# A four-block graph network on one core: biases, normalisations and constant products moved between engines

**Profile.** The page is one execution under the profiler, slowest core; times in us unless marked ns, Lnnn a source line. Parts: engine busy times, 40 slices in busy tenths (PEclk is TensorE's granted clock), DMA queues, the critical chain, the costliest instruction groups (busy, mean ns, idle before and its releaser), DMA issues.

```text
span 1319.4 us, 15024 instructions
## 1 busy us (share of the span) xinstructions
PE 1157.8 (88%) x5730; PEld 885.9 (67%) x5730; DVE 868.7 (66%) x1535; ACT 461.9 (35%) x684; POOL 269.6 (20%) x318
## 2 busy tenths in 40 slices
PE   7987736668789998899999999999999999889884
PEld 3654523334458976898789878898779878646553
DVE  5797645545744357667777567767677567945885
ACT  1102640000014442336235443336235342215883
POOL 1376348888500001000110001000110001110001
PEclk9988767789889999899999999999999999768998
DMA  6356993222151142021120201012110321000001
GB/s 178 102 139 177 289 258 74 51 49 48 8 174 57 33 129 90 27 80 49 33 65 1 104 25 65 33 65 65 32 42 24 104 64 55 18 0 1 1 1 39
DMA packets 48554, 93.95 MB, mean 71 GB/s; under 512 B 17339, under 2 KB 17739, under 8 KB 47069
## 3 DMA queue, kind: packets, MB, share of 16 engines
q1 hardware_dynamic: 27988, 71.77, 17.4%
q0 software_dynamic: 20480, 20.99, 7.0%
HBM read 74.65 MB, written 17.91 MB: 70 GB/s over the span
## 4 chain that ended last, share of the span: by engine, by line
PE 65%; DVE 15%; POOL 10%; issue 4%; DMA 3%; ACT 3%; SPq 0%; DVEq 0%; POOLq 0%; ACTq 0%
PE ps L1532 15%; PE ps L1585 15%; PE ps L1560 8%; POOL logit_ring L609 6%; PE ps L1565 4%; PE ps L1728 4%; PE ps L1619 4%; POOL arena L603 2%; PE ps L1699 2%; DVE arena L1481 2%; DMA logits_scratch<-arena 2%; DVE arena L1480 2%; PE ps L1808 2%; PE ps L1548 2%; DVE arena L963 2%
## 5 line engine op out<-in xcount | busy, mean ns | idle before, releaser
L1532 PE MATMUL ps<-arena 125*128 125x314 f32 (+5 forms) x820 | 227.6, 463 | 14.9 <-DVE neg_max L1083 10.9
L1532 PEld LDWEIGHTS ps<-arena 125*128 125x128 f32 (+5 forms) x820 | 144.6, 190 | 87.3 <-DVE neg_max L1083 15.8
L1699 PE MATMUL ps<-arena 125*125 125x512 f32 x192 | 118.9, 713 | 65.1 <-DVE arena L1112 64.3
L593 POOL TENSOR_TENSOR var_eps<-mean_var,ln_consts 125x1 f32<-125x1 f32 x65 | 14.4, 222 | 767.1 <-DVE mean_var L1230 548.4
L603 POOL DMA_INDIRECT arena<-value_scratch,src_idx x80 | 101.7, 1272 | 97.2 <-DMA value_scratch<-arena 35.3
L609 POOL DMA_INDIRECT logit_ring<-logits_scratch,pair_idx x80 | 106.6, 1332 | 24.4 <-issue 24.4
L1619 PE MATMUL ps<-ident,arena 125*125 125x125 f32 x625 | 79.7, 281 | 12.1 <-ACT arena L899 7.6
L1619 PEld LDWEIGHTS ps<-ident,arena 125*125 125x125 f32 x625 | 74.6, 192 | 21.8 <-ACT arena L899 8.7
L1699 PEld LDWEIGHTS ps<-arena 125*125 125x125 f32 x192 | 32.5, 212 | 67.3 <-issue 66.9
L1700 PEld LDWEIGHTS ps<-arena 125*125 125x125 f32 x192 | 40.0, 208 | 54.7 <-issue 54.7
L819 ACT ACTIVATE arena<-arena,neg_max 125x628 f32<-125x628 f32 x80 | 64.7, 811 | 16.0 <-DVE neg_max L1336 16.0
(11 more groups left out here) (275 smaller groups left out, 2723.8 us busy)
## 6 DMA issues: line engine op xcount, KB each, us to landing
logits_scratch<-arena SPq DMA_DIRECT2D x5, 2187.5 KB
arena<-in_m_w SPq DMA_DIRECT2D x8, 1024.0 KB, 6.4
arena<-in_w_up SPq DMA_DIRECT2D x4, 1024.0 KB, 7.9
arena<-in_w_down SPq DMA_DIRECT2D x4, 1024.0 KB, 10.2
arena<-in_wq SPq DMA_DIRECT2D x4, 1024.0 KB, 5.1
arena<-in_wk SPq DMA_DIRECT2D x4, 1024.0 KB, 5.2
arena<-in_wv SPq DMA_DIRECT2D x4, 1024.0 KB, 5.2
arena<-in_wo SPq DMA_DIRECT2D x4, 1024.0 KB, 5.4
```

Source lines behind the costliest of these rows:

```text
L1532: last = mm(out_view[:, place:place + HALF_W], w, r[:, lo:lo + HALF_W], start=n == 0, stop=n == len(pairs) - 1 and not open_end)
L1699: mm(ps[0:TILE, 512 * j:512 * j + 512], onehot, VG[slot][:, u, :], start=False, stop=True, skip_group_check=True)
```

**Starting point.**

| | us |
|---|---|
| median of 3 runs | 1312.39 (1309.33 to 1314.87) |
| profiled execution, its own time | 1321.21 |
| its span | 1319.4 |
| PE busy | 1157.8 (88%) |
| DVE busy | 868.7 (66%) |
| ACT busy | 461.9 (35%) |
| POOL busy | 269.6 (20%) |
| mean granted clock of PE | 0.922 |

**Computes.**

```python
for block in (block0, block1, block2, block3):
    x = layernorm(x + block(x))
```

**Modification.** Every bias is added to X on DVE by one operation over all five tiles (`add_bias`), each from a row that SP broadcasts to 125 partitions shortly before (`load_bias`); PE's bias products, their loads and DVE's preparation go. Block 2's hidden bias becomes an fp32 product of a row of ones. At block 0's end one set of statistics serves both norms: POOL works out the second one's rstd from the variance of the first, ACT normalises X, and DVE makes the first layer's input from it in two operations. The end norms of blocks 1 to 3 are scaled on ACT with a shift from POOL. For layer 3, XIN is loaded earlier, and it and the bias are added ahead of the hidden split; the head constants and half of the logarithm parts go behind the statistics. The weight split of wk on ACT goes behind the first inputs, DVE's `up_low(1)` behind the norm. PE takes 101 constant 16-bit products (`keep_busy`, into PSUM that a later product overwrites) at places where it waits.

```diff
...
+    def load_bias(n):
+        if n:
+            sp.wait_ge(sig("bias_added"), n)
+        load(BIAS[:, 0, :], bias_rows[n, :].partition_broadcast(TILE), "bias")
+
+    load_bias(0)
...
+    load_bias(1)
...
+    load_bias(2)
...
         B.wait_filled(sp, ("s", i, 3, NT - 1))
+        load_bias(3 + 2 * i)
...
             B.wait_filled(sp, ("av", i, H1 - 1))
+            sp.wait_ge(sig("x1_stored"), 32)
+            node_transfer(XIN, rows_view(x1_d), "ld_x1")
...
         B.wait_filled(sp, ("m1", i, FT - 1))
         if i < LAYERS - 1:
             load_weight("wk", i + 1)
+            load_bias(4 + 2 * i)
...
-        else:
-            sp.wait_ge(sig("x1_stored"), 32)
-            node_transfer(XIN, rows_view(x1_d), "ld_x1")
...
-    powers(front, pool_chain, 2 * NT)
...
+    for t in range(NT):
+        now = slice(t, t + 1)
+        pool.wait_ge(sig("var_ready"), LAYER_NORMS + t + 1)
+        pool_chain(pool, g.tensor_tensor(vare[:, now], mv[:, t, 1:2], lnc[:, 0:1], ALU.add))
+        pool_chain(pool, g.tensor_tensor(rstd[:, now], vare[:, now], lnc[:, 1:2], ALU.pow))
+        g.tensor_scalar(shift[:, now], mv[:, t, 0:1], rstd[:, now], -1.0, ALU.mult, ALU.mult).then_inc(sig("block0_shift"), 1)
+        pool_chain(pool, g.tensor_scalar(vare[:, now], mv[:, t, 1:2], rstd[:, now], rstd[:, now], ALU.mult, ALU.mult))
+        pool_chain(pool, g.tensor_tensor(vare[:, now], vare[:, now], lnc[:, 0:1], ALU.add))
+        g.tensor_tensor(rstd2[:, now], vare[:, now], lnc[:, 1:2], ALU.pow).then_inc(sig("rstd_ready"), 1)
...
+    for n in range(3):
...
+            pool.wait_ge(sig("var_ready"), BACK_NORMS + n * NT + t + 1)
+            pool_chain(pool, g.tensor_tensor(vare[:, t:t + 1], mv[:, t, 1:2], lnc[:, 0:1], ALU.add))
+            pool_chain(pool, g.tensor_tensor(rstd[:, t:t + 1], vare[:, t:t + 1], lnc[:, 1:2], ALU.pow))
+            g.tensor_scalar(shift[:, t:t + 1], mv[:, t, 0:1], rstd[:, t:t + 1], -1.0, ALU.mult, ALU.mult
+                            ).then_inc(sig("shift_ready"), 1)
...
     weight_high("wq", 0)
-    weight_high("wk", 0)
+    for t in range(NT):
+        act.wait_ge(sig("block0_shift"), t + 1)
+        a.activation(X[:, t, :], X[:, t, :], ACT.Identity, bias=shift[:, t:t + 1], scale=rstd[:, t:t + 1]
+                     ).then_inc(sig("x1_ready"), 1)
...
     input_high(0, 1)
+    weight_high("wk", 0)
...
+    def back_norm(n, tiles, done):
...
+        for t in tiles:
+            act.wait_ge(sig("shift_ready"), n * NT + t + 1)
+            a.activation(X[:, t, :], X[:, t, :], ACT.Identity, bias=shift[:, t:t + 1], scale=rstd[:, t:t + 1]).then_inc(sig(done), 1)
+
     for t in range(NT):
+        if t % 2 == 0:
+            back_norm(0, PAIRS[t // 2], "xn_ready3")
...
+        if t % 2 == 0:
+            back_norm(1, PAIRS[t // 2], "xn_ready3")
...
-    dve.wait_ge(sig("ld_bias"), 32)
-    v.tensor_copy(BPICK.rearrange("p b n -> p (b n)"), BPICKF)
-    dve_chain(dve, v.tensor_copy(BRAWH, BRAW))
-    dve_chain(dve, v.scalar_tensor_tensor(BRAW, BRAWH, col("part_b", 0, BROWS), BRAW, ALU.mult, ALU.add))
-    dve_chain(dve, v.tensor_copy(BRAWH, BRAW))
-    v.scalar_tensor_tensor(BPARTS, BRAWH, col("part_b", 1, BROWS), BRAW, ALU.mult, ALU.add).then_inc(sig("biases_ready"), 1)
...
+    biases = Chain(sig("bias_added"))
...
+    def add_bias(n):
...
+        dve.wait_ge(sig("ld_bias"), 16 * (n + 1))
+        biases(dve, v.tensor_tensor(X, X, BIAS.to_broadcast([TILE, NT, D]), ALU.add))
...
+    dve.wait_ge(sig("ld_x"), 32)
+    add_bias(0)
     up_low(0)
-    up_low(1)
-    dve.wait_ge(sig("ld_x"), 32)
     norm(front, NT, XN, add_rows(A, "o"))
...
+    up_low(1)
...
+    add_bias(1)
...
     weight_low("wq", 0)
-    norm(front, 2 * NT, X, block0_end, done=sig("x1_ready"))
-    dve.wait_ge(sig("x1_ready"), NT)
-
-    v.memset(PT[:, :, :, NODES:W], 0.0).then_inc(sig("padding_ready"), 1)
-    dve.wait_ge(sig("padding_ready"), 1)
...
+    def end_stats(n):
...
+        block0_sum(PAIRS[n][0])
+        for t in PAIRS[n]:
+            dve_chain(dve, v.bn_stats(stats[:, t, :], X[:, t, :]))
+            v.bn_aggr(mv[:, t, :], stats[:, t, :]).then_inc(sig("var_ready"), 1)
...
+    def first_input(t):
...
+        key = ("c", 0, 1, t)
+        dve.wait_ge(sig("x1_ready"), t + 1)
+        dve.wait_ge(sig("rstd_ready"), LAYER_NORMS + t + 1)
+        B.wait_filled(dve, key)
+        v.scalar_tensor_tensor(XN[:, t, :], X[:, t, :], rstd2[:, t:t + 1], B.view(key)[:, 0:D], ALU.mult, ALU.mult
+                               ).then_inc(sig("scaled1"), 1)
+        dve.wait_ge(sig("scaled1"), t + 1)
+        B.release(key, v.tensor_tensor(XN[:, t, :], XN[:, t, :], B.view(key)[:, D:2 * D], ALU.add))
+
+    end_stats(0)
+    end_stats(1)
+    end_stats(2)
+    pads(dve, v.memset(PT[:, :, :, NODES:W], 0.0))
     mid_pads(1)
-    mid_stats(0)
     for t in range(NT):
-        if t + 1 < NT:
-            mid_stats(t + 1)
-        mid_var(0, 1, t)
-        mid_scale(0, 1, t)
-        if t >= 1:
-            mid_shift(0, 1, t - 1)
-    mid_shift(0, 1, NT - 1)
-    for t in range(NT):
-        mid_low(0, 1, t)
+        first_input(t)
+        if t >= 2:
+            mid_low(0, 1, t - 2)
+    mid_low(0, 1, NT - 2)
+    mid_low(0, 1, NT - 1)
...
         key_low(3)
+        if i == 0:
+            dve.wait_ge(sig("x1_stored"), 32)
+        add_bias(2 + 2 * i)
...
-        if i == 0:
-            dve.wait_ge(sig("x1_stored"), 32)
...
+        if i == LAYERS - 1:
+            dve.wait_ge(sig("ld_x1"), 32)
+            dve_chain(dve, v.tensor_tensor(X, X, XIN, ALU.add))
+            add_bias(3 + 2 * i)
         for f in range(FT):
...
+            if f == 0 and i < LAYERS - 1:
+                add_bias(3 + 2 * i)
...
-    make_log_counts(C2, "lc2_half")
+    v.tensor_scalar(LC, C2, 1.0, None, ALU.max).then_inc(sig("lc2_half"), 1)
...
-    for side in range(2):
...
-    dve_chain(dve, v.tensor_tensor(CONST_FG[:, 0:H3], CONST_FG[:, 0:H3], ab[0:1, :], ALU.add))
-    v.memset(ONES, 1.0).then_inc(sig("const_ready"), 1)
...
+    def back_stats(pair):
...
         for t in pair:
             dve_chain(dve, v.bn_stats(stats[:, t, :], X[:, t, :]))
             v.bn_aggr(mv[:, t, :], stats[:, t, :]).then_inc(sig("var_ready"), 1)
-        for t in pair:
-            dve.wait_ge(sig("rstd_ready"), BACK_NORMS + base + t + 1)
-            v.tensor_scalar(X[:, t, :], X[:, t, :], mv[:, t, 0:1], rstd[:, t:t + 1],
-                            ALU.subtract, ALU.mult).then_inc(sig(done), 1)
...
+    def head_constants():
...
+        for side in range(2):
+            dve_chain(dve, v.tensor_tensor(WA_PROD[0:1, :], ROWS[0:1, 0, :], AW[0:1, side, :], ALU.mult))
...
     for n, pair in enumerate(PAIRS):
-        tiles = slice(pair[0], pair[-1] + 1)
         mid_add(("m2", LAYERS - 1, n), pair)
-        dve_chain(dve, v.tensor_tensor(X[:, tiles, :], X[:, tiles, :], XIN[:, tiles, :], ALU.add))
         if n == 2:
             v.memset(HIDR[:, :, HID2:HID2 + 1], 1.0).then_inc(sig("ones_ready"), 1)
-        back_norm(0, pair, "xn_ready3")
+        back_stats(pair)
+        if n == 0:
+            v.memset(ONES, 1.0).then_inc(sig("const_ready"), 1)
+    dve_chain(dve, v.tensor_scalar(LTMP["lc2_half"], C2, 0.5, -BIG, ALU.is_lt, ALU.mult))
...
+    head_constants()
     for n, pair in enumerate(PAIRS):
...
+        dve.wait_ge(sig("xn_ready3"), pair[-1] + 1)
...
-        back_norm(NT, pair, "xn_ready3")
+        back_stats(pair)
...
-    def bias_row(out_view, bias, stop=False):
...
-        return mm(out_view, BPICK[:, bias, :], BPARTS, start=True, stop=stop)
...
-        if bias is not None:
-            for b in range(len(pair)):
-                bias_row(r.view(key)[:, 512 * b:512 * b + 512], bias)
...
+    def keep_busy(view, count):
...
+        for _ in range(count):
+            mm(view[:, 0:512], iota16[:, 0:TILE], iota16[:, 0:512], start=True, stop=True)
...
-    for key in (("hid",), ("q", FT - 1), ("k", FT - 1), ("cond",)):
+    for key in (("hid",), ("q", FT - 1), ("k", FT - 1)):
         A.wait_evacuated(pe, key)
+    keep_busy(A.view(("q", FT - 1)), 6)
+    A.wait_evacuated(pe, ("cond",))
     pe.wait_ge(sig("zeros_ready"), 1)
...
     group_end("agg_done")
+    keep_busy(ps[0:TILE, 3584:4096], 15)
     pe.wait_ge(sig("agg_ready"), NT)
     norm_columns(A, ("at",), V, "agg_ready", 0)
     pe.wait_ge(sig("lone_weight_low"), 1)
...
-        for b in range(len(PAIRS[n])):
-            bias_row(A.view(("down", n))[:, 512 * b:512 * b + 512], 1)
...
+    keep_busy(A.view(("up", FF0 - 1)), 14)
     for n in range(3):
         A.wait_evacuated(pe, ("down", n))
...
+        r.claim(pe, ("pt", h, 0))
+        if h < 2:
+            keep_busy(r.view(("pt", h, 0)), (6, 3)[h])
+        pe.wait_ge(sig("exps_done3"), NT * (h + 1))
...
-    pe.wait_ge(sig("padding_ready"), 1)
...
         B.claim(pe, key)
+        keep_busy(B.view(key), busy)
         B.wait_evacuated(pe, ("c", i, n, t))
...
-    turn_input(0, 1, 0)
-    turn_input(0, 1, 1)
+    turn_input(0, 1, 0, 4)
```

(20 more changed lines are left out.)

94 lines of the change are left out of this document (34 added, 60 removed).

**Effect.** Faster: a run takes 2.3% less time than it did.

The changed kernel takes **1281.34 us** (median of 10 runs, 1275.53 to 1285.41) against 1311.6 for the kernel before in the same session (1306.03 to 1317.12): ratio 0.977, 95% interval 0.974 to 0.979. The time lies inside the predicted range, 10 us above the predicted 1271 and 1.3 above the forecast's own 1262 to 1280: 30 of the forecast 41.5 us came. The two profiled executions, 1321.21 and 1277.82, differ by more (43.4), as that of before was longer than any of these 10 runs.

A forecast was written before the change was run, and what follows sets the result against it. PE was taken to bound block 1's layers, POOL and DMA block 0's gathers, and DVE's statistics and norms the seams, where PE's clock halves. Step gains sum to 41.5 us: 1312.4 to 1271, own range 1262 to 1280, full range 1260 to 1288.

The forecast's parts named there:

- Step 1: Block 0's edge counts: six constant products fill a PE wait and hold the clock, 0.8 us won (0 to 1.3).
- Steps 2 and 3: Aggregation to up: faster transposes, removed biases, moved weight split, 3.5 us (0.5 to 4.5); down: five bias products gone, 1.2.
- Step 4: End of block 0: one statistics set fewer, POOL's six operations per tile set the end, 7.8 us won (2 to 8.5).
- The rival that POOL's price would pace this end: End of block 0: POOL's new operations cost 0.57 us or more, gain 5, total 1274; chance 0.1.
- Step 5: Layers 0 to 2: bias products gone, 1.5 us in m2 and 0.95 in o per layer, 7.4 (3 to 8).
- step 6: Layer 3's end to block 3's weights: shorter DVE chain and held clock, 21 us won (10 to 24).
- Steps 7 and 8: Heads: constant products lose 0.5 us (2 lost to 1 won); end: ACT copies leave the last norm, 0.3 won.
- 1283 for a clock not held: Clock isn't held through step 6, which then gives about 10 us: 1283; chance 0.2.
- 1282 for DVE's adds: DVE's bias adds in the layers, 22.6 us, come half onto the path: 1282; chance 0.1.
- The slow rival: Constant products run at half clock, 43.4 us, and overrun the stalls: slower or no change, 1319; chance 0.04.

The follow-up runs named there:

- after: The first profiled execution of the changed kernel, 1277.82 us; the changed kernel's median is 1281.34 us.
- better1: Changed kernel with two of four head weight sets behind layer 3's last hidden split and a logarithm pass behind POOL's last shift: 1271.17 us, ratio 0.970.
- no_seam_products: Changed kernel without the 41 constant products between layer 3 and block 3's weights: 1285.95 us, ratio 0.981.
- startup_back: Changed kernel with the two start-up bias loads and DVE's five preparing operations put back, results unused: 1282.72 us, ratio 0.977.
- Before_again: The kernel before, unchanged, profiled a second time: one run, 1308.77 us.
- no_first_six: Changed kernel without the six constant products ahead of the edge counts: 1278.21 us, ratio 0.974.
- late_counts: Changed kernel with the 1.5 MB load of the finished counts held back until all logits are gathered: 1275.90 us, ratio 0.972.
- no_products: Changed kernel without its 101 constant products: 1285.32 us, ratio 0.979.

**Why the prediction came out 10 us low, step by step.**

**Step 1 failed: block 0's start gave nothing, by the medians it lost.** The edge counts themselves began their last group 1.0 to 2.9 us earlier (at 117.1 and 117.7 before, 114.8 and 116.1 after), about as reckoned or more. But the prediction let that reach the end, and it doesn't: behind them stand waits for the logits' gathers, among them the one that meets the 1.5 MB load (9.62 us in after). Median less tail less the 1.8 between span and own time gives an estimate of when that stage ends: 362 to 364 for before, 367 to 370 for after, so 3 to 8 late instead of 0.8 early. For same-code starts the estimate scatters too (better1 364.5, no_seam_products 364.2), kernels without the six products lie at 360 to 364; whether those products do it stays open. The preparation of the biases at the start, which the prediction left out, is worth nothing (startup_back).

**Steps 2 and 3 held.** The 15 products stand in the stall, and the transposes behind them run at the full rate (PE's timeline of after; the earlier trace rows had 4.43):

```profile
366.61 3.45 PE L1663 MATMUL ps<-iota_row 128*125 128x512 f16 x15
370.53 2.36 PE L1648 MATMUL ps<-ident,arena 125*128 125x125 f32 x20 [0.47 <-DVE arena L1141]
```

3.2 us came against the first profile of before (6.1 against the second), 1.3 in the down stage. The page TensorE: Matmul & The Clock Gate of the Trainium skill (Part 4, PE-mode transpose), by which the full clock doesn't engage for transposes, was weighed against the clock being held over them. The trace decides: the seams full of transposes read 1.00 with products between them. Without these they read 0.62 to 0.70, but PE also stands still for longer there, so no run shows transposes by themselves.

**Step 4: the time held, 8.1 against 7.8, the path did not.** One tile's six operations on POOL, in the timeline of after:

```profile
511.74 0.19 POOL L659 TENSOR_TENSOR var_eps<-mean_var,ln_consts 125x1 f32<-125x1 f32 x1
512.01 0.55 POOL L660 TENSOR_TENSOR rstd<-var_eps,ln_consts 125x1 f32<-125x1 f32 x1
512.67 0.26 POOL L661 TENSOR_SCALAR minus_mean_rstd<-mean_var,rstd 125x1 f32<-125x1 f32 x1
512.90 0.34 POOL L662 TENSOR_SCALAR var_eps<-mean_var,rstd 125x1 f32<-125x1 f32 x1
513.33 0.19 POOL L663 TENSOR_TENSOR var_eps<-var_eps,ln_consts 125x1 f32<-125x1 f32 x1
513.60 0.55 POOL L664 TENSOR_TENSOR rstd_again<-var_eps,ln_consts 125x1 f32<-125x1 f32 x1
```

0.26 and 0.34 were taken at 0.30; a tile takes 2.37 (511.74 to 514.11) against 2.6. But POOL doesn't set the end, as the prediction had it. Its last operation, DVE's first one on that tile, and PE's last transposes before the first q product at 521.32:

```profile
515.97 0.55 POOL L664 TENSOR_TENSOR rstd_again<-var_eps,ln_consts 125x1 f32<-125x1 f32 x1
...
519.39 0.74 DVE L1313 SCALAR_TENSOR_TENSOR arena<-arena,rstd_again,ps 125x512 f32<-125x512 f32 x1
...
520.91 0.65 PE L1817 MATMUL ps<-ident,arena 125*128 125x125 f32 x4 [0.67 <-DVE arena L1316]
```

POOL is done at 516.52, and DVE takes the tile up 2.9 later: it waited until 512.70 for the condition products, which PE takes behind 14 constant ones, and worked without a gap from there. POOL's five tiles took 11.9 instead of 13.0, the way from there to the first q product 4.8 instead of 3.7, so that the sum came out nearly right is luck. The rival that POOL's price would pace this end fell: the price was lower, and the 2.7 that it reckoned with would have gone into these 2.9.

**Step 5 was undersized: 9.9 and 10.5 came, not 7.4, more than its high bound of 8.** Per layer the part with the m2 stage gave 2.2 (1.5 taken), the o stage 0.9 (0.95 taken). The adds stay hidden, 2.82 each behind the first hidden split. The o stage is DVE's: PE waits there for the last tile (PE's timeline of after, the same in layers 1 and 2 with 1.45 and 1.46):

```profile
633.25 0.62 PE L1817 MATMUL ps<-ident,arena 125*128 125x125 f32 x4 [1.44 <-DVE arena L1264]
```

**Layer 3 and step 6: the clock's mechanism was right, the size off, and a wait was left out.** To the first product of the aggregation 8.1 and 8.2 us came, as forecast in sum. Within that, layer 3 gave 0.9 where nothing was set: 2.8 up to m1 and 0.6 in m1, less 2.5 that the m2 products lost behind the hidden splits, whose first came 1.6 later behind m1, as reckoned. The seam behind it gave 7.2 where 8 was set. But the aggregation gave 1.4 (or nothing, against the second profile) instead of 3, and the stretch behind it 7.4 or 3.6 instead of 10. Two causes show.

First, the clock of before was read from one execution. Before_again, over the stretches of the second seam and of the wx products behind it, and below it the first profile's wx stretch:

```profile
1160.00:1182.00 22.00, 14.40 (x56) 7.14 (x54) 12.81 (x25) 3.64 (x6) 4.04 (x10) 0.69 0.00 0
1182.00:1198.00 16.00, 16.00 (x70) 12.38 (x71) 10.42 (x18) 12.27 (x21) 0.00 (x0) 1.00 0.01 2
```

```profile
1190.00:1210.00 20.00, 19.40 (x71) 14.61 (x72) 10.51 (x18) 12.72 (x22) 0.00 (x0) 0.83 0.01 1
```

In the second execution the clock was up for the wx products without any help, and 0.69 stands where the prediction had 0.53. The aggregation took 6.89 there instead of 8.33. What is up anyway can't be won: the whole step, 16.9 against the first profile, is 11.7 against the second, where 21 was forecast.

Second, the changed kernel has a late last tile of its own, and lost the clock in two places. DVE's timeline of after: the residual add and the bias add of layer 3, the last hidden split, and the logarithm pass and long add behind the last statistics.

```profile
1077.05 2.81 DVE L1444 TENSOR_TENSOR arena<-arena 125x2560 f32<-125x2560 f32 x1
1079.90 2.82 DVE L1175 TENSOR_TENSOR arena<-arena 125x2560 f32<-125x2560 f32 x1
...
1093.61 0.81 DVE L1448 TENSOR_TENSOR hidden_low<-arena,hidden_high 128x628 fp32r<-128x628 f32 x1
...
1107.71 1.76 DVE L1487 TENSOR_SCALAR arena<-arena 125x3140 f32<-125x3140 f32 x1
1109.51 3.44 DVE L1489 TENSOR_TENSOR arena<-arena 125x3140 f32<-125x3140 f32 x1
```

POOL's and PE's timelines of after in the same stretch:

```profile
1106.97 0.55 POOL L673 TENSOR_TENSOR rstd<-var_eps,ln_consts 125x1 f32<-125x1 f32 x1
1107.62 1.90 POOL L674 TENSOR_SCALAR minus_mean_rstd<-mean_var,rstd 125x1 f32<-125x1 f32 x1
...
1109.75 3.61 POOL L673 TENSOR_TENSOR rstd<-var_eps,ln_consts 125x1 f32<-125x1 f32 x1
1113.45 1.95 POOL L674 TENSOR_SCALAR minus_mean_rstd<-mean_var,rstd 125x1 f32<-125x1 f32 x1
```

```profile
1094.48 0.50 PE L1623 MATMUL ps<-weight_high,hidden_high 128*125 128x512 f32 x1 [1.95 <-DVE hidden_low L1448]
...
1096.05 0.63 PE L1623 MATMUL ps<-weight_high,hidden_high 128*125 128x512 f32 x1
...
1116.31 0.65 PE L1949 MATMUL ps<-ident,arena 125*128 125x125 f32 x4 [0.53 <-ACT arena L898]
...
1120.32 6.89 PE L1577 MATMUL ps<-arena 125*65 125x314 f32 x20 [0.62 <-ACT arena L907]
```

The 5.6 us of adds make the last split late; PE stands 1.95, the products behind it take 0.63 instead of 0.39, and PE itself becomes the pace of the first transposes. This drop costs nothing up to the aggregation, though. In startup_back, no_first_six and late_counts, which have the same code there, the same stall leaves the products at 0.39 to 0.40, and the aggregation begins 159.9 to 160.9 us behind layer 3's first q product, against 159.6 in after. PE's timeline of startup_back, behind the last split and at the last tile:

```profile
1094.11 0.49 PE L1637 MATMUL ps<-weight_high,hidden_high 128*125 128x512 f32 x1 [1.96 <-DVE hidden_low L1462]
1094.44 0.40 PE L1637 MATMUL ps<-weight_low,hidden_high 128*125 128x512 f32 x1
...
1115.27 0.65 PE L1963 MATMUL ps<-ident,arena 125*128 125x125 f32 x4 [1.41 <-ACT arena L905]
```

What holds both back is the last tile, at the end of the same norms. POOL's pow, 0.55 for the other tiles, takes 3.61 while DVE runs its long operations, and the product behind it 1.95. PE waits for that tile, 0.53 us or, where it came earlier, 1.41, and has only short products left; the clock reads 0.79 under the aggregation of after, and the aggregation takes 6.9 us, 7.0 to 8.2 in the other three. This is the term that step 6 lacked: it had 1.2 for POOL's product and ACT's scale at the first tile, and nothing for what DVE's long operations, now placed behind the statistics, do to POOL at the last. The same two places in better1, PE and then POOL:

```profile
1086.93 0.50 PE L1627 MATMUL ps<-weight_high,hidden_high 128*125 128x512 f32 x1 [0.86 <-DVE hidden_low L1448]
1087.27 0.39 PE L1627 MATMUL ps<-weight_low,hidden_high 128*125 128x512 f32 x1
...
1113.17 5.48 PE L1581 MATMUL ps<-arena 125*65 125x314 f32 x20 [0.62 <-ACT arena L907]
```

```profile
1103.55 0.55 POOL L673 TENSOR_TENSOR rstd<-var_eps,ln_consts 125x1 f32<-125x1 f32 x1
```

The stall of 1.95 is gone (0.86 is that of the third split, 0.88 in after), and the clock stays; the pow is back at 0.55; the aggregation takes 5.48, where the prediction had reckoned 5.3 for the full clock. From layer 3's first q product to the last wx product better1 is 21.5 us shorter than the first profile of before, the forecast's size, and 16.3 shorter than the second. So the terms of step 6 were those of a kernel in which POOL's last tile comes in time and the clock never drops behind it. better1 alters both places at once, and neither edit ran alone. Of its 4.7 us of tail 3.2 stand ahead of the aggregation and 1.4 in it. The last statistics are taken 146.3 us behind layer 3's first q product in better1 as in startup_back, and POOL's last pow follows them, so an earlier split by itself could hardly have brought the last tile earlier; this is argued from the rows, not tried.

**Steps 7 and 8.** 0.9 and 2.3 were lost from the wx products to the end, where 0.2 was forecast and 2 was the bound of step 7. In no_products this stretch takes 109.2 (one execution), so the constant products are 0.7 to 1.4 of it.

**The rivals.** 1283 for a clock not held and 1282 for DVE's adds lie nearer to the measured time than the forecast's 1271, yet neither mechanism came: the seams read 1.00, and the clock dropped most in the two stretches beside them. The DVE adds did come onto the path, in layer 3 alone (1.6 us), where the prediction had them. POOL's operations were slow at another place than the rival had them. The slow rival fell. The GPSIMD Engine Reference of the Trainium skill (section 8, Key points), by which POOL contends with VectorE's instructions in a 2-port perf mode or with two SBUF inputs, agrees with the 3.61 at layer 3's end, beside DVE's 125x3140 add with two operands in SBUF. The end of block 0 (0.19 to 0.55) doesn't test it, as DVE's operations on tensors there take one operand from PSUM or have one alone. The trace shows the like of the 3.61 beside the logarithm pass, which has one operand: 1.90 for the tensor-scalar at 1107.62; no row shows in which mode that pass runs.

**What to carry to other kernels.**

Constant products in a stall are worth what PE's next work wins, so shorten the chain that PE waits for first, and then fill what is left of the stall: here the same products gave 3 to 5 us of the tail on the old chains and 12.6 on the new ones. A gain that is reckoned from a low clock should be bounded by a second execution, as what one profile shows at 0.53 another may show at 0.69 with nothing changed. Before taking time off a stage's start, look for what ends it: 5 us at the first gather were worth none at the end of the aggregation. A sum that comes out right doesn't show the path: step 4 was right by two errors of 1.1 us. And work moved off one chain should be looked at beside the engine that runs there: DVE's long passes, put behind the statistics, held up POOL's last tile.
